# A graph layer on one core: 78 instead of 88 node blocks by count matrix, and 189 instead of 173 rounds of gathers

**Profile.** The page is one execution under the profiler, slowest core; times in us unless marked ns, Lnnn a source line. Parts: engine busy times, 40 slices in busy tenths (PEclk is TensorE's granted clock), DMA queues, the critical chain, the costliest instruction groups (busy, mean ns, idle before and its releaser), DMA issues.

```text
span 2326.3 us, 51022 instructions
## 1 busy us (share of the span) xinstructions
PE 2265.2 (97%) x19386; PEld 1380.9 (59%) x19386; DVE 1172.2 (50%) x3714; ACT 1300.7 (56%) x2319; POOL 1687.1 (73%) x1785
## 2 busy tenths in 40 slices
PE   3799999999999999999999999999999999999998
PEld 2466666666666666666666666566666666665665
DVE  8654544545454544545455445445545545454442
ACT  6555555555555555555555555555555555555553
POOL 6777776777777776777777777677777777677771
PEclk9999999999999999999999999999999999999999
DMA  8422222222222222222222222122222222222220
GB/s 215 114 58 60 60 62 55 61 62 60 61 59 63 61 61 53 59 60 60 61 61 64 60 62 61 50 62 60 62 60 62 60 61 61 57 56 60 60 62 23
DMA packets 111897, 149.30 MB, mean 64 GB/s; under 512 B 35060, under 2 KB 82227, under 8 KB 111649
## 3 DMA queue, kind: packets, MB, share of 16 engines
q0 software_dynamic: 57472, 117.82, 19.4%
q1 hardware_dynamic: 54177, 28.15, 4.4%
HBM read 137.03 MB, written 8.81 MB: 63 GB/s over the span
## 4 chain that ended last, share of the span: by engine, by line
PE 95%; DVE 2%; DMA 1%; issue 1%; SPq 1%; DVEq 0%; ACT 0%
PE apply_ps L650 61%; PE build L634 13%; PE sum_ps L616 9%; PE misc L659 2%; PE misc L700 2%; PE misc L678 1%; PE misc L702 1%; PE misc L701 1%; PE misc L703 1%; PE misc L665 1%; PE misc L658 1%; DMA key_dram<-fin 1%; PE misc L592 1%; PE misc L664 0%; DMA x<-in_edge_type 0%
## 5 line engine op out<-in xcount | busy, mean ns | idle before, releaser
L551 POOL DMA_INDIRECT rows<-in_x,src_t x1730 | 1642.6, 950 | 577.5 <-issue 498.5
L650 PE MATMUL apply_ps<-x,cnt 128*128 128x385 bf16 x8624 | 1541.1, 327 | 2.6 <-DVE sd L1174 2.6
L836 ACT ACTIVATE cnt<-build 128x784 bf16<-128x784 f32 x1408 | 1078.9, 817 | 548.0 <-PE build L634 547.9
L650 PEld LDWEIGHTS apply_ps<-x,cnt 128*128 128x128 bf16 x8624 | 847.2, 100 | 528.6 <-issue 32.8
L1152 DVE TENSOR_TENSOR acc_deg<-misc,acc_deg 2x32 f32 x346 | 62.0, 179 | 711.7 <-PE misc L659 583.0
L634 PE MATMUL build<-hot_q,hot_p 64*128 64x196 bf16 x5632 | 373.6, 250 | 19.7 <-ACT cnt L836 19.0
L1107 DVE TENSOR_TENSOR hot_q<-const_ps,key_pq 128x784 bf16<-128x784 bf16 x704 | 390.4, 555 | 0.0
L634 PEld LDWEIGHTS build<-hot_q,hot_p 64*128 64x128 bf16 x5632 | 205.8, 94 | 223.2 <-issue 203.9
L1107 DVE TENSOR_TENSOR hot_p<-const_ps,key_pq 128x512 bf16<-128x512 bf16 x704 | 291.0, 413 | 32.9 <-DVE acc L1154 21.0
L819 ACT ACTIVATE sg<-sum_ps 128x129 f32<-128x129 f32 x173 | 48.2, 278 | 421.4 <-PE sum_ps L616 407.6
L616 PE MATMUL sum_ps<-rows,hot 128*64 128x129 f32 x3460 | 232.6, 280 | 1.0 <-DMA rows<-in_x,src_t 1.0
(11 more groups left out here) (176 smaller groups left out, 952.8 us busy)
## 6 DMA issues: line engine op xcount, KB each, us to landing
rows<-in_x,src_t POOLq DMA_INDIRECT x1730
cnt<-in_x SPq DMA_DIRECT2D x13, 448.0 KB, 4.5
x_u<-in_x SPq DMA_DIRECT2D x43, 64.0 KB
out<-out_sb SPq DMA_DIRECT2D x43, 64.0 KB
key_dram<-fin SPq DMA_DIRECT2D x12, 196.5 KB, 2.5
x_u<-in_x SPq DMA_DIRECT2D x40, 53.5 KB
out<-out_sb SPq DMA_DIRECT2D x40, 53.5 KB
win_i<-in_dst SPq DMA_DIRECT2D x22, 64.0 KB
```

The costliest lines, as they stand in the source:

```text
L551: pool.indirect_dma_start(out=rows[:, slot, 0:D], out_offset=None, in_=x, in_offset=bass.IndirectOffsetOnAxis(ap=src_t[:, col:col + 1], ax ...
L650: last = pe.matmul(apply_ps[:, 0:385], cnt[:, k % 2, b, :], x3[:, b, 0:385], start=(b == 0), stop=(b == XBLOCKS - 1))
L836: act.activation(o, i.rearrange("p h (m b) -> p b h m", b=XBLOCKS), ACT.Copy).then_inc(evacuated, 1)
```

**Timings so far.**

| what | us |
|---|---|
| time, median of 3 runs (2329.35 to 2333.34) | 2331.18 |
| the profiled execution: its own time | 2328.16 |
| the profiled execution: its span | 2326.3 |
| TensorE matmul busy in the span | 2265.2 (97%) |
| TensorE weight loads busy (beside the matmuls) | 1380.9 (59%) |
| GpSimd busy | 1687.1 (73%) |
| ScalarE busy | 1300.7 (56%) |
| VectorE busy | 1172.2 (50%) |
| busy share of the DMA engines, 120 to 2200 us | 0.23 to 0.24 |

**Computes.**

```python
# x: 12500 nodes x 128; 400000 edges, sorted by dst; etype is 0 or 1
m_data = x[src] @ W_data.T + b_data
m_ctrl = x[src] @ W_control.T + b_control
msg = where((etype == 0)[:, None], m_data, m_ctrl)
agg = segment_sum(msg, dst, num_segments=12500)
out = relu(agg + x @ W_self.T + b_self)
return layernorm(x + out)
```

**Change tried.** There are 78 blocks by count matrix (4992 nodes, where it was 5632). The gathers begin at edge tile 1235 in place of 1395, so 1890 tiles are gathered in 189 rounds, where there were 1730 in 173. Key fetches come to 40 in place of 44. The steps with builds are 624 in place of 704, and the rounds are spread over 628 steps, three or four steps apart. Within a round GpSimd waits for a build at two places in place of three. The outputs of the gathered nodes follow fewer steps behind the end of their epoch.

```diff
-BLOCKS = 88
+BLOCKS = 78
 DENSE = BLOCK * BLOCKS
-GATHER_0 = 1395
+GATHER_0 = 1235
...
-KEY_TILES = 1441
+KEY_TILES = 1287
...
-QUARTER = (0, 0, 0, 1, 1, 2, 2, 2, 3, 3)
+THIRD = (0, 0, 0, 0, 1, 1, 1, 2, 2, 2)
...
-    places = (BATCHES + APPLY_AT) // 4 - (0 if BLOCKS == 86 else 1)
-    spare = places - PAIRS
-    left_out = {2 * ((places * (2 * i + 1) // (2 * spare)) // 2) + 1 for i in range(spare)}
-    gather_step = [4 * j for j in range(places) if j not in left_out][:PAIRS]
+    gather_step = [(BATCHES + 4) * j // PAIRS for j in range(PAIRS)]
     assert len(gather_step) == PAIRS
...
         for i in range(k):
-            t, o = ((9, 10), (11, 15), (19, 23))[i]
+            t, o = ((7, 8), (8, 11), (12, 16))[i]
             wanted.append((end + t, Unit(cut[i], cut[i + 1] - cut[i], end + t, end + o, False, e % 2, cut[i] - base)))
...
                 if ps >= AHEAD:
                     pool.wait_ge(rows_used, ps - AHEAD + 1)
                 for i in range(2 * GT):
-                    if ps >= AHEAD and i and QUARTER[i] != QUARTER[i - 1]:
-                        n = gather_step[ps - AHEAD] + QUARTER[i]
+                    if ps >= AHEAD and i and THIRD[i] != THIRD[i - 1]:
+                        n = gather_step[ps - AHEAD] + THIRD[i]
                         if n < BATCHES:
                             pool.wait_ge(built, 2 * (n + 1))
```

**Effect.** Run time went up by 7.0%.

The kernel became slower: 2492.81 us after (median of 8 runs, 2492.08 to 2494.12) against 2330.05 us before (8 runs), a ratio of 1.0698 with a 95% interval of 1.0686 to 1.0709. The profiled execution of after took 2491.22 us, with a span of 2489.2 us, 162.9 us more than the span of before.

What follows compares the result with a forecast made beforehand. GpSimd's indirect DMAs at 1.25 us each were taken as the bound: last gather at 2280 + 195 - 37 = 2438 us, some 36 us behind it and 5 us from span to time give 2478 us, range 2455 to 2500 us.

Steps and rivals of the forecast that it cites:

- GpSimd's pitch as the floor: GpSimd's indirect DMAs: each takes 1.25 us start to start, the 0.30 us gap included; 156 more cost 195 us.
- The way to the other side: GpSimd's 0.30 us gap is a hidden wait; at 0.95 us a fetch TensorE bounds, about 2140 us; chance of faster 0.05.
- The saving of TensorE does not reach the end: TensorE's matmuls: alone it would end about 190 us earlier, but it then needs less than GpSimd and waits for rows.
- Waits of GpSimd vanish: GpSimd before gathers: its 37 us of real waits for sums go, so the last gather starts near 2438 us.
- What follows the last gather: Kernel's end: landing, last sums, last block's apply and final outputs take some 36 us, where 46 us passed before.

**Why the prediction was right, and what it mis-sized.**

The main cause of the slowdown is the number of indirect DMAs on GpSimd. Each takes 1.25 us from start to start, 0.94 to 0.95 us of it shown as busy and 0.30 us as a gap, and GpSimd was already issuing them one after the other before the change, with some 40 us of real waits (idle time beyond that gap) in 2326. The change raised them from 1774 to 1930. With 156 gathers put into the kernel before, and nothing else changed, the time went from 2328.45 to 2470.93 us; with a tenth of the gathers left out of the kernel after, it went from 2492.81 to 2261.87 us (one run). TensorE did get less to do, but it stood waiting for the rows: 144.1 us in the kernel after, 1.0 us before.

**GpSimd's pitch as the floor: right.** The prediction took the 0.30 us gap for a fixed cost and not a wait, and so 1.25 us for each fetch, whatever TensorE does. It stayed 0.30 us when TensorE got less to do, when GpSimd's waits for builds were taken away (2487.52 us), and when every gather moved half the bytes (2486.44 us). The way to the other side, that the gap is a hidden wait and the time falls to 2140 us, is refuted by this. What the 1.25 us is made of stays open, as every gather had 128 pieces. The Trainium skill says in "Perfetto Trace Analysis", section "DMA Instruction — SWDGE (GPSIMD)", that the end which the profiler shows for such an instruction is that of descriptor generation and not of the data's movement. The trace agrees: with half the bytes the shown duration was 944 ns against 947, and the rows of that run landed 2.5 us (median) after their issue, well behind the shown end.

**The saving of TensorE does not reach the end: right, but it was sized too large.** The prediction let TensorE alone end about 190 us earlier. With two of ten gathers left out of the kernel after, so that TensorE bounds, it took 2208.58 us (one run), 122 us under the kernel before. The sum of the matmuls was near (2089.6 us busy against 2265.2 - 190 = 2075 reckoned); what failed is the silent assumption that TensorE would stay as free of waits as before: its idle time went from 61.1 to 117.0 us. The forecast did not suffer, because 2209 us is still far under what GpSimd needs. The new schedule (even spacing of the rounds, GpSimd's waits for builds at two places, earlier outputs) costs TensorE time of its own: with 88 blocks and the old number of gathers it took 2384.22 us, 56 us over the kernel before. TensorE then waits 21.7 us for keys and 12.0 us for VectorE to read off a block, where it was 1.2 and 2.6 us; that is 30 of the 51 us between the profiled spans. That these waits come from rounds sliding against the fixed places of keys and blocks is argued, not shown. After the change they are spent in time in which TensorE would have waited for rows anyway: GpSimd, which sets the end, shows no gap longer than 0.33 us after 101 us. The prediction also had TensorE waiting for rows in every round; it did in 95 of 189, which changes nothing at the end.

**Waits of GpSimd vanish: right for the old ones, but new ones came.** The last gather was forecast to start at 2438 us; it started at 2449.2. The prediction took away the 37 us in which GpSimd waited for sums and put nothing in their place. The kernel after has 15 us of real waits in the first 101 us. Three lines of the start of the kernel after, by engine (start, duration, in brackets the idle time before and what ended it), first VectorE, then TensorE, then GpSimd:

```profile
41.99 0.49 DVE L981 CAST x<-x 122x640 f32<-122x640 int32 x1 [16.61 <-DMA x<-in_edge_type]
```

```profile
44.37 2.29 PE L581 MATMUL build<-ident,x 122*128 122x122 f32 x10 [18.55 <-DVE x L986]
```

```profile
51.81 0.95 POOL L548 DMA_INDIRECT rows<-in_x,src_t  x1 [9.10 <-PE sum_ps L613]
```

At the start the edge lists of the gathers are loaded in three pieces and turned by TensorE. More rounds make the third piece 122 rows long in place of 90. It landed late, so VectorE, then TensorE began late (44.37 us, where the third list was turned at 28.58 us before the change), and GpSimd, which may run only two rounds ahead of the sums, stood 9.10 us for the first of them. The other 6 us are four shorter waits for builds and sums up to 100 us; whether they too follow from the late list is not shown. As GpSimd was nowhere idle later, what it lost there stayed lost until the end. The new schedule with the old counts, and so with 90 rows, turned the list at 28.17 us, so the delay comes with the sizes and not with the spacing. The Trainium skill says in "DMA: Bandwidth & Descriptors", section "Why a DMA increments its semaphore by 16 and not by 1", that a DMA uses the largest number of engines, 16 at most, that divides the outer sizes; an estimate by that page is 15 engines for 90 rows and 2 for 122. The trace agrees in direction: VectorE waited 16.61 us for the 122 rows, and before the 90 only 0.54 us, for another engine; from 20 to 32 us the core moved 86 to 113 GB/s after the change and 257 to 272 before. No run here changed the row count alone, so that it is the cause is not shown.

**What follows the last gather: 4 us too small.** 36 us were taken and 40.0 us measured. The forecast is 2438 us for the last gather, 36 behind it and 5 from span to time, some 2479 us. The last gather came 11.2 us later, what follows it took 4.0 us more, and from span to time it was 3.6 us in place of 5: together 13.8 us, which gives the 2492.81 us measured.

**What to carry to other kernels.**

Read an engine that issues DMAs by its pitch from start to start, not by its busy share: 73% busy with a constant gap after each instruction was an engine with hardly 2% left. Before work is moved from one engine to another, count the instructions that the other gets and multiply by that pitch. Here the change was worth 122 us to TensorE, as measured where TensorE bounds, and the 156 fetches that it brought cost GpSimd 195 us. A chain of waits that splits nearly evenly between two engines need not mean that they hold each other up: compare each listed wait with the gap that the waiting engine always has.

**What the runs showed of the hardware that was not expected.**

- The pitch of an indirect DMA of 128 pieces did not depend on the bytes: 944 ns and a gap of 0.30 us with 256 bytes a piece, 947 ns and 0.30 us with 512, while the core's traffic was 34 and 60 GB/s.
- With a list load of 122 rows the start was held up by 16 us (list turned at 44.37 us), with one of 90 rows it was not (28.58 and 28.17 us), nor by the loads of 128 rows before it (23.42 us). No run changed the row count alone.
- TensorE's granted clock fell when it waited for rows. Its mean was 0.963 to 0.974 over the runs after the change, 0.990 to 0.998 over those of the kernel before, and 0.998 with two gathers of ten left out. In the stretch from 996 to 1000 us, behind a round whose last five tiles TensorE had to wait for one by one from 992 us on, it was 0.50, the lower of its two levels (1.2 GHz); from 1004 to 1010 us, after back-to-back matmuls, it was 1.00 (2.4 GHz). Twelve apply matmuls took 2.98 us at 1000.70 us and 2.14 us at 1004.35 us. At the end it cost nothing, since GpSimd's fetches set the end. Three stretches of the kernel after, with the busy time and instructions of TensorE, its weight loads, VectorE, ScalarE and GpSimd, and then the granted clock, the DMA share and GB/s:

```profile
996.00:1000.00 4.00, 3.21 (x17) 2.14 (x18) 0.00 (x0) 1.76 (x4) 2.86 (x4) 0.50 0.20 52
1000.00:1004.00 4.00, 4.00 (x25) 2.33 (x23) 1.71 (x6) 0.24 (x1) 3.08 (x4) 0.70 0.26 69
1004.00:1010.00 6.00, 5.80 (x48) 3.22 (x44) 3.94 (x15) 3.69 (x7) 4.47 (x6) 1.00 0.20 55
```

The third number from the right is the clock: 0.50, 0.70 and 1.00.
